# A graph layer on one core: bias shared by GpSimd and TensorE, setup tables reordered, the last sums closed on GpSimd, and the spread cut in two halves

### What does this kernel compute?

```python
# x (100000, 32) f32, src and dst (50000,) int32, dst sorted, edge_attr_2 (50000, 2) in 0..1
h = jnp.maximum(_layernorm(x, axis=-1), 0.0)
# basis (E, 9): products of two linear hats over a 3x3 grid, from edge_attr_2
messages = jnp.einsum('ek,ei,kio->eo', basis, h[src], weight)          # weight (9, 32, 32)
out = jnp.zeros((100000, 32)).at[dst].add(messages)
degree = jnp.zeros((100000,)).at[dst].add(1)
out = out / jnp.maximum(degree, 1.0)[:, None]
out = out + h @ root_w.T + root_b
return x + out
```

### What does the change do?

- Setup: the bias is loaded ahead of the weights, once more to all 128 partitions, and its VectorE preparation moves ahead of the weight preparation; the transpose of the root weights on TensorE and its copy on VectorE move behind the table work.
- For odd chunks the bias matmul on TensorE is gone. GpSimd adds the bias to the nodes in SBUF, 10 groups after the chunk's front, between its gathers.
- Chunks that close at step 96 or later (seven of them): VectorE writes the mean of all 16 blocks to SBUF, and GpSimd adds it to the nodes, after its last gather.
- The spread over eight maps becomes two instructions of four maps each; TensorE waits for each half ahead of the matmuls that read it. The centering of the next group, which stands ahead of them, waits for both halves.
- `rstd` and the degree move from SBUF to PSUM.

```diff
@@ setup, SyncE
                 load_rows(src_r[:], src, idx_rows_in)
+                sp.dma_start(bias_r[:], root_b ... .broadcast_to([3, C])).then_inc(bias_in, 16)
+                sp.dma_start(bias[:], root_b ... .broadcast_to([P, C])).then_inc(bias_all_in, 16)
                 for q in range(4):
                     sp.dma_start(w_c[q * C:(q + 1) * C, :, :], ...)
...
-                sp.dma_start(bias_r[:], root_b ... .broadcast_to([3, C])).then_inc(bias_in, 16)
@@ setup, VectorE
-                dve.wait_ge(root_up, 1)
-                nc.vector.tensor_copy(root_t[:], bank[3][:, 0:P])
-
                 dve.wait_ge(range_up, 1)
...
                 clear()
-                dve.wait_ge(bias_in, 16)
-                (eight small instructions that split the bias into bf16 parts; now ahead of the weights)
+                dve.wait_ge(root_up, 1)
+                nc.vector.tensor_copy(root_t[:], bank[3][:, 0:P]).then_inc(root_turned, 1)
@@ setup, TensorE
                 pe.wait_ge(consts_made, CONSTS)
-                pe.wait_ge(root_in, 4 * 16)
-                nc.tensor.transpose(bank[3][:, 0:P], root_bd[:], ident[:]).then_inc(root_up, 1)
                 pe.wait_ge(step_done, TABLE_STEPS + 1)
...
                 last.then_inc(tables_up, 1)
+                pe.wait_ge(root_in, 4 * 16)
+                nc.tensor.transpose(bank[3][:, 0:P], root_bd[:], ident[:]).then_inc(root_up, 1)
@@ GpSimd
+                        def add_bias(c):
+                            pool.wait_ge(T["summed"], c + 1)
+                            pool.wait_ge(bias_all_in, 16)
+                            nodes = node[c % RING][:].rearrange("p (b c) -> p b c", b=CB)
+                            nc.gpsimd.tensor_tensor(nodes, nodes, bias[:].unsqueeze(1).broadcast_to([P, CB, C]), ALU.add
+                                                    ).then_inc(T["pool_biased"], 1)
+                        def close_nodes(c):
+                            pool.wait_ge(T["mean"], c + 1)
+                            pool.wait_ge(T["pool_biased"], (c + 1) // 2)
+                            nc.gpsimd.tensor_tensor(node[c % RING][:], node[c % RING][:], means[c % 2][:], ALU.add
+                                                    ).then_inc(T["pool_closed"], 1)
                         for g in range(EARLY, GRP):
...
+                            for c in pool_biases_after(g):
+                                add_bias(c)
+                        for c in POOL_CLOSES:
+                            close_nodes(c)
@@ VectorE
-                            nc.vector.scalar_tensor_tensor(
-                                out=spread[g % 2][:, 1:K, :], in0=ps_xc.unsqueeze(1).broadcast_to([P, MAPS, P]),
-                                scalar=0.0, in1=maps[g % MAP_SLOTS][:], op0=ALU.max, op1=ALU.mult
-                            ).then_inc(S["spread_done"], 1)
+                            for half in range(2):
+                                k = slice(half * MAPS // 2, (half + 1) * MAPS // 2)
+                                nc.vector.scalar_tensor_tensor(
+                                    out=spread[g % 2][:, 1 + k.start:1 + k.stop, :],
+                                    in0=ps_xc.unsqueeze(1).broadcast_to([P, MAPS // 2, P]), scalar=0.0,
+                                    in1=maps[g % MAP_SLOTS][:, k, :], op0=ALU.max, op1=ALU.mult).then_inc(S["spread_done"], 1)
...
                         def add_root(c):
-                            dve.wait_ge(T["biased"], c + 1)
+                            dve.wait_ge(T["part"], c + 1)
+                            if not on_pool(c):
+                                dve.wait_ge(T["biased"], c // 2 + 1)
...
+                        def mean_for_pool(c):
+                            dve.wait_ge(T["rdeg"], c + 1)
+                            dve.wait_ge(T["summed"], c + 1)
+                            if c - 2 in POOL_CLOSES:
+                                dve.wait_ge(T["pool_closed"], c - 2 - POOL_CLOSES[0] + 1)
+                            nc.vector.tensor_tensor(blocks(means[c % 2][:], CB), sums_of(c)[:, :, 0:C],
+                                                    pv_deg.unsqueeze(2).broadcast_to([P, CB, C]), ALU.mult
+                                                    ).then_inc(T["mean"], 1)
...
                             if s in close:
-                                mean_message(close[s])
+                                if close[s] in POOL_CLOSES:
+                                    mean_for_pool(close[s])
+                                else:
+                                    mean_message(close[s])
...
-                            if s in close:
+                            if s in close and close[s] not in POOL_CLOSES:
                                 add_mean(close[s])
@@ TensorE
                         def center_rows(g):
                             if g >= 1:
-                                pe.wait_ge(S["spread_done"], g)
+                                pe.wait_ge(S["spread_done"], 2 * g)
...
-                            pe.wait_ge(S["spread_done"], g + 1)
                             for n, k in enumerate((MIDDLE,) + ORDER):
+                                if n in (1, 1 + MAPS // 2):
+                                    pe.wait_ge(S["spread_done"], 2 * g + 1 + n // 2 // 2)
                                 last = nc.tensor.matmul(...)
...
                             if 0 <= s - 1 < GRP:
                                 make_messages(s - 1)
-                            if s in summing:
+                            if s in summing and not on_pool(summing[s]):
                                 add_bias(summing[s])
```

More of the change, by code:

```diff
@@ L27 @@
 DIRECT = 15
+BIAS_LAG = 10
 FRONT_PACE = 2
@@ L115, in build_gnn @@
         quarter = sb("quarter", [P, C])
+        bias = sb("bias", [P, C])
         ones = sb("ones", [3, P], BF16)
@@ L140, in build_gnn @@
         bias_parted = sem("bias_parted")
+        bias_all_in = sem("bias_all_in")
         step_done = sem("step_done")
@@ L148, in build_gnn @@
         root_up = sem("root_up")
+        root_turned = sem("root_turned")
         early_in = [sem(f"early_in{g}") for g in range(EARLY)]
@@ L234, in load_tables @@
                 load_rows(src_r[:], src, idx_rows_in)
+                sp.dma_start(bias_r[:], root_b.rearrange("(a c) -> a c", a=1).broadcast_to([3, C])).then_inc(bias_in, 16)
+                sp.dma_start(bias[:], root_b.rearrange("(a c) -> a c", a=1).broadcast_to([P, C])).then_inc(bias_all_in, 16)
                 for q in range(4):
@@ L239, in load_tables @@
                     sp.dma_start(root_bd[b * C:(b + 1) * C, b * C:(b + 1) * C], root_w).then_inc(root_in, 16)
-                sp.dma_start(bias_r[:], root_b.rearrange("(a c) -> a c", a=1).broadcast_to([3, C])).then_inc(bias_in, 16)
                 sp.wait_ge(maps_made, 2)
@@ L329, in make_tables @@
                 nc.vector.tensor_scalar(below[:], bound[:], -1.0, None, ALU.add)
+                nc.vector.memset(ones[:], 1.0)
+                nc.vector.tensor_scalar(minus_first[:], col_f[0:3, :], 1.0, -1.0, ALU.min, ALU.mult)
+                nc.vector.tensor_scalar(minus_second[:], col_f[0:3, :], 2.0, -1.0, ALU.is_equal, ALU.mult)
                 def clear():
@@ L367, in make_tables @@
                                             maps_r[:, :, 2:4, :], ALU.mult).then_inc(maps_made, 1)
+                dve.wait_ge(bias_in, 16)
+                step(nc.vector.tensor_copy(bias_1[:], bias_r[:]))
+                step(nc.vector.tensor_tensor(bias_2[:], bias_r[:], bias_1[:], ALU.subtract))
+                step(nc.vector.tensor_copy(bias_3[:], bias_2[:]))
+                step(nc.vector.scalar_tensor_tensor(out=bias_r[:], in0=bias_1[:], scalar=minus_first[:, 0:1], in1=bias_r[:],
+                                                    op0=ALU.mult, op1=ALU.add))
+                step(nc.vector.scalar_tensor_tensor(out=bias_r[:], in0=bias_3[:], scalar=minus_second[:, 0:1], in1=bias_r[:],
+                                                    op0=ALU.mult, op1=ALU.add))
+                nc.vector.tensor_copy(bias_parts[:].rearrange("p (b c) -> p b c", b=CB),
+                                      bias_r[:].unsqueeze(1).broadcast_to([3, CB, C])).then_inc(bias_parted, 1)
                 dve.wait_ge(weights_in, 4 * 16)
@@ L456, in turn_tables @@
                 pe.wait_ge(bias_parted, 1)
+                pe.wait_ge(root_turned, 1)
             load_tables(nc.sync)
@@ L482, in build_gnn @@
             std = [tmp(f"std{s}", [P, GT]) for s in range(2)]
-            rstd = [tmp(f"rstd{s}", [P, GT]) for s in range(2)]
             scaled = [tmp(f"scaled{s}", [P, GT, MAX_WIN]) for s in range(2)]
@@ L486, in build_gnn @@
             placed = [tmp(f"placed{s}", [P, GT, MAX_WIN, CW]) for s in range(2)]
+            means = [tmp(f"means{s}", [P, CC]) for s in range(2)]
             nrelu = tmp("nrelu", [P, CC])
@@ L489, in build_gnn @@
             nrstd = [tmp(f"nrstd{s}", [P, CB]) for s in range(2)]
```

(52 more changed lines are left out.)

### What does the profiler show before the change?

How to read it: one execution, slowest core, us unless ns; L and a number is a source line. 1 busy time by engine, 2 the same in 40 slices (tenths; PEclk the granted TensorE clock), 3 DMA queues, 4 the chain that set the end, 5 groups by cost and what they waited for, 6 DMA issues and landing times. The chain is left out here.

```text
span 600.8 us, 14536 instructions
## 1 busy us (share of the span) xinstructions
PE 530.6 (88%) x4138; PEld 456.4 (76%) x4138; DVE 486.3 (81%) x1370; ACT 361.2 (60%) x1104; POOL 372.3 (62%) x398
## 2 busy tenths in 40 slices
PE   0259999999999999999999999999899998999971
PEld 0239898989888888988888887888677777778751
DVE  8636676777778878878898888898988989899986
ACT  6736767666766666666666655665555556555530
POOL 6777677777777677776777766666665666650000
PEclk9999999999999999999999999999999999999995
DMA  8898867677787777988789697788879678867524
GB/s 256 291 179 160 152 137 155 137 160 149 140 155 170 137 151 148 181 161 156 154 147 182 144 179 133 159 150 161 162 137 168 139 145 167 153 129 146 101 42 68
DMA packets 237012, 92.21 MB, mean 153 GB/s; under 512 B 216446, under 2 KB 222720, under 8 KB 236836
## 3 DMA queue, kind: packets, MB, share of 16 engines
q1 hardware_dynamic: 222194, 79.18, 64.6%
q0 software_dynamic: 12544, 6.45, 9.0%
q10 hardware_dynamic: 2196, 5.66, 3.0%
HBM read 71.58 MB, written 14.41 MB: 143 GB/s over the span
## 5 line engine op out<-in xcount | busy, mean ns | idle before, releaser
L155 POOL DMA_INDIRECT xg<-in_x_dram,src_idx x368 | 348.0, 946 | 155.6 <-issue 93.8
L911 PE MATMUL bank<-w_bd,spread 128*128 128x128 f32 x1764 | 219.0, 279 | 20.8 <-DVE placed L667 20.6
L911 PEld LDWEIGHTS bank<-w_bd,spread 128*128 128x128 f32 x1764 | 205.3, 192 | 29.3 <-DVE placed L667 28.5
L689 DVE TENSOR_TENSOR agg<-agg,bank 128x99 f32 (+4 forms) x392 | 114.4, 292 | 47.2 <-issue 12.4
L655 DVE SCALAR_TENSOR_TENSOR spread<-bank,maps 128x1024 f32<-128x1024 f32 x98 | 119.6, 1221 | 17.2 <-ACT spread L812 7.8
L835 ACT ACTIVATE onehot<-iota_row,minus_plane 128x128 f32<-128x128 f32 x392 | 126.4, 409 | 0.0
L923 PE MATMUL bank<-placed,onehot 128*128 128x198 f32 (+4 forms) x784 | 122.6, 298 | 2.8 <-DVE agg L689 2.7
L923 PEld LDWEIGHTS bank<-placed,onehot 128*128 128x128 f32 x784 | 106.5, 192 | 4.6 <-issue 2.7
L807 ACT ACTIVATE sq<-bank 128x128 f32<-128x128 f32 x98 | 27.2, 277 | 110.3 <-PE bank L893 110.3
L667 DVE TENSOR_TENSOR placed<-scaled,bank 128x384 f32<-128x384 f32 (+4 forms) x98 | 66.0, 674 | 0.6 <-PE bank L911 0.6
L709 DVE TENSOR_TENSOR node<-node,bank 128x512 f32<-128x512 f32 x49 | 33.6, 685 | 36.1 <-PE bank L970 36.1
(11 more groups left out here) (116 smaller groups left out, 543.0 us busy)
## 6 DMA issues: line engine op xcount, KB each, us to landing
maps<-basis_maps SPq DMA_DIRECT2D x392, 128.0 KB
node<-in_x_dram SPq DMA_DIRECT2D x48, 256.0 KB, 5.4
out_dram<-node SPq DMA_DIRECT2D x48, 256.0 KB, 3.5
xg<-in_x_dram,src_idx POOLq DMA_INDIRECT x368
agg<-zeros ACTq DMA_DIRECT2D x1, 5120.0 KB, 28.2
basis_maps<-maps_r SPq DMA_DIRECT2D x1, 1024.0 KB, 14.5
basis_maps<-maps_r SPq DMA_DIRECT2D x1, 512.0 KB, 10.9
attr_r<-in_edge_attr_dram ACTq DMA_DIRECT2D x1, 384.0 KB
```

The costliest lines, as they stand in the source:

```text
L155: return nc.gpsimd.indirect_dma_start(out=rows, out_offset=None, in_=x, in_offset=bass.IndirectOffsetOnAxis(idx, 0)).then_inc(landed, 16)
L689: nc.vector.tensor_tensor(a, a, ps_win[t][:, 0:win * CW], ALU.add).then_inc(S["win_added"], 1)
L911: last = nc.tensor.matmul(ps_msg[:, 0:GT * C], spread[g % 2][:, n, :], w_bd[:, k, :], start=(n == 0), stop=(n == K - 1))
```

### What were the times without the change?

| what | value |
|---|---|
| time, median of 3 runs | 605.88 us (603.65 to 607.49) |
| the profiled execution | 602.47 us, span 600.8 us |
| mean granted TensorE clock | 0.988 |
| TensorE matmul busy | 530.6 us (88%) |
| TensorE weight load busy | 456.4 us (76%) |
| VectorE busy | 486.3 us (81%) |
| ScalarE busy | 361.2 us (60%) |
| GpSimd busy | 372.3 us (62%) |

### What happened to the run time?

New time over old: 1.0109, so slower.

The changed kernel took 610.12 us (median of 10 runs, 609.31 to 611.91) against 603.51 us for the kernel before in the same comparison (10 runs). The ratio is 1.0109, 95% interval 1.0085 to 1.0134: slower by 1.1%, where 597 us and a gain were forecast. The profiled execution took 609.79 us, with a span of 608.1 us (600.8 us before). Medians take every run, while the ratios leave out runs over 1.5% above the fastest of their kernel, which here are two runs of the kernel with the weights ahead of the bias loads.

What follows compares the result with a forecast made beforehand. TensorE was taken to bound the early steps and VectorE the late ones and the end. Sum: 605.9 - 5 (bias) + 2.5 (spread) - 6 (closes) + 1 (final close) - 1.5 (setup) = 597 us, range 589 to 605 us.

Steps and rivals of the forecast that it cites:

- the spread cut in two: Late half, VectorE: saves nothing as the centering waits for both halves; costs perhaps 0.05 us a step, plus 2.5 us.
- The bias on GpSimd: First half, TensorE: 24 bias matmuls of 0.384 us leave, about 14 while TensorE bounds the step; minus 5 us.
- The setup: Before the loop: tables finish some 3 us sooner, but the first spread waits for the maps' load; minus 1.5 us.
- The end: Last closes: VectorE loses two instructions in each of seven, minus 6 us; the final close on GpSimd returns about 1 us.
- VectorE is the bound there: At the end: VectorE bounds the seven closes, so losing a 0.65 and a 0.25 us instruction gives minus 6 us.
- the slower final close: End of the run: the final close is slower on GpSimd than on VectorE, plus about 1 us.
- The rival: First half, GpSimd: additions of 3 us or more make gathers the bound, near 613 us; chance of slower 0.09.

### Why was the prediction wrong?

The forecast was 9 us less than the kernel before, and it came to 6.6 us more. (The sum set out from 605.9 us, the median of three runs; over ten runs the kernel before took 603.5 us.) Four terms of the sum can be compared with what the traces show, where "the loop" is the stretch from the first to the last of VectorE's transposes of the gathered rows, one in each step.

**The main cause of the outcome is the spread cut in two.** The prediction gave it 2.5 us in the late half of the run and called that all. With the spread put back whole and nothing else touched, the kernel took 599.58 us instead of 610.12 us, and the loop 9.7 us less. So with the spread whole the other parts together came out faster than the kernel before (603.5 us). The reasoning on its use was right: TensorE centers the next group ahead of the messages, and that centering waits for both halves, so the cut gives no message an earlier start. TensorE's waits ahead of the message matmuls (L968) in the changed kernel name VectorE's placing (L709), and the spread shows only ahead of the centering (L949):

```profile
PEld bank L968 <- DVE placed L709: 31.4, 47, 1.4
...
PE bank L968 <- DVE placed L709: 21.9, 33, 1.2
...
PEld bank L949 <- DVE spread L697: 15.7, 21, 1.3
```

What failed was the price, in two pieces:

- The cost in every step. Two instructions of 0.683 us replace one of 1.221 us. The pair ran from start to end in 1.28 us against 1.22 us, and the steps that VectorE bounds grew by 0.07 us. That is what is left of the 9.7 us beside the collision below, about 4 us where 2.5 us were forecast.
- **A collision that the prediction did not have at all: 5.6 us.** VectorE's instruction that closes the last block of a chunk reads two operands from SBUF (the sums and the nodes). Beside one of GpSimd's additions it took up to 1.86 us instead of 0.25 us. With the addend read from PSUM instead (which leaves the nodes out of one block in 16), the spread still cut, the same instruction took 0.24 us even beside an addition, and the loop got 5.6 us shorter. With no bias additions on GpSimd there was no long one either. All five ended 0.06 us behind the end of the addition, and none was a wait by semaphore, as the additions it asks for were long done. The cut matters here through time: it shifts VectorE by tenths of a microsecond, and the instruction fell on an addition five times in 42. With the spread whole it was held once. With the weights first and all closes on VectorE besides, it was held twice in 49. So this piece is the work of two parts of the change, and which steps it hits is a matter of phase, that is, of luck. The Trainium skill, in "SBUF — State Buffer", section "Who interferes with whom", says that a VectorE instruction with two SBUF inputs contends with a GpSimd instruction that reads SBUF. The trace agrees: the five held instructions of the loop had two such inputs, and beside the same additions no VectorE instruction of the loop with one was more than 0.1 us longer than usual.

**The bias on GpSimd: right in direction, undersized.** The prediction took 5 us off, for the 14 of 24 matmuls (0.385 us each) that leave while TensorE is full. With every bias back on TensorE the loop took 542.7 us; with the bias on GpSimd and the collision gone (the addend from PSUM, the spread cut in both) it took 534.2 us. That is 8.5 us, near the 9.2 us of all 24, and 1.5 us of it came behind step 46, so the late steps gained too. In the changed kernel as it was, only 2.9 us of it was left (539.7 us); the 5.6 us of the collision are the rest.

**The setup: the sign was wrong.** The prediction read the wait for the root weights at 20.60 us, saw that reordering takes it away, and counted minus 1.5 us. It did not ask what the two loads of the bias, placed ahead of the weights, do to the weights. SyncE's four issues of the weights began at 4.72 us instead of 4.01 us and took 4.32 us instead of 1.96 us, and VectorE, which takes its work in order, waited for them until 27.51 us instead of 17.72 us with the tables behind that wait. Those two loads alone, put into the kernel before, raised the time by 0.9% (ratio 1.0088), with 4.1 to 4.3 us left in every later step. The weights ahead of the bias loads in the changed kernel brought the first step 6.9 us forward, of which 2.8 us lasted (its runs took near 599.5 us or 606.4 to 609.4 us, against 609.3 to 611.9 us). The rest went into waits of the first steps, 6.11 us for the maps and 5.75 us for the first nodes; the prediction had named the one for the maps. But even without the delay its minus 1.5 us weren't there. With the weights first the first transpose was 3.6 us earlier than in the kernel before, and steps 3 to 5 were still 0.3 to 0.5 us later. Why 0.7 us of delay costs the weights nearly 10 us isn't settled. A fill of zeros of 5.1 MB is issued by ScalarE at 4.23 us, which is behind the first weight load of the kernel before and ahead of all in the changed one. That fits, but it was not tried.

**The end: minus 5 us net was forecast, and it came to plus 2.6 us.** The seven closes did lose instructions on VectorE, but the stretch from the last transpose to the last close took 24.8 us against 25.0 us before. With all closes back on VectorE it took 25.2 us. So the step that failed was "VectorE is the bound there", by which each instruction gone was worth its duration. The 0.65 us addition of the mean had stood between two of the additions of windows to `agg`. In the last steps of the loop this looks so, first in the kernel before, then in the changed one:

```profile
585.86 0.36 DVE L689 TENSOR_TENSOR agg<-agg,bank 128x198 f32 x1 [0.21 <-DVE agg L689]
...
586.14 0.65 DVE L744 TENSOR_TENSOR node<-node,bank 128x480 f32<-128x480 f32 x1
...
586.70 0.35 DVE L689 TENSOR_TENSOR agg<-agg,bank 128x198 f32 x1
```

```profile
591.11 0.36 DVE L731 TENSOR_TENSOR agg<-agg,bank 128x198 f32 x1 [0.21 <-DVE agg L731]
...
591.68 0.36 DVE L731 TENSOR_TENSOR agg<-agg,bank 128x198 f32 x1 [0.21 <-DVE agg L731]
```

The two additions to `agg` moved from 0.84 to 0.57 us apart, as the second now waits 0.21 us for the first: 0.27 us saved, not 0.65. Two losses took back about 1 us. In step 99 VectorE's load of four window starts took 1.05 us instead of 0.34 us, which isn't explained (with closes on GpSimd such a load took 0.7 us or more near there in all five kernels, with closes on VectorE 0.35 us at most), and GpSimd's last bias addition stood in front of its first close and held it to 582.13 us, which delayed a mean by 0.27 us.

Behind the last close the program then took 8.1 us to end, where it took 5.3 us before. With closes on VectorE it took 5.3 to 5.7 us (four kernels), with closes on GpSimd 8.1 us (five kernels). The difference is mostly GpSimd's drain, the instruction by which it ends its part of the loop: 7.93 us from 598.70 us on, 6.6 us beyond the end of its last addition, while SyncE stood ready at 604.3 us. That costs 2.4 us, which the prediction's 1 us for the slower final close did not hold. With the closes back on VectorE the drain was over long before, and the kernel took 607.70 us, 2.4 us less.

**The rival was not what happened.** The prediction named gathers that GpSimd can't issue in time, if an addition took 3 us or more. An addition took 1.28 us, where half of that was expected, and in the changed kernel VectorE shows no idle time ahead of any of its 98 transposes. GpSimd was full from 90 to 330 us, with 48 or 49 instructions in every 60 us and 1.25 us from one gather to the next, but its lead held.

With the spread whole, the weights first and all closes on VectorE, and only the bias still on GpSimd, the kernel took 592.25 us, ratio 0.9818 to the kernel before (0.9772 to 0.9865). By the profiles the start lost 3.4 us, the spread 9.7 us and the end 2.6 us, and the bias gained 8.5 us: 7.2 us together, against the 7.3 us by which the span grew. Against the forecast the end is off by as much as the spread (7.6 and 7.2 us), the setup by 4.9 us, and the bias by 3.5 us the other way.

### What carries over to other kernels?

Work moved to GpSimd is paid for at VectorE's instructions with two SBUF inputs: list these before moving anything, and give each a PSUM operand if one is to be had. Work that GpSimd does last holds the end of the program for its drain, here 6.6 us beyond the last addition. Before cutting an instruction so that its reader may start earlier, look at what the reader does just ahead; if that waits for the whole, the cut only adds. And a small load placed ahead of a load that others wait for isn't small: compare the time from issue to landing of what stands behind it.

### What did the hardware show that was not expected?

- The long instruction was longer than the addition that it met: 1.79 us from 199.34 us on, beside an addition drawn from 199.78 to 201.07 us. VectorE started first by the trace and was held all the same. A lead of 0.28 to 0.52 us was held in nine cases (three kernels), one of 0.93 us, with the spread whole, was not. A hold that begins before the drawn start of the addition would fit; drawn spans on GpSimd are rough, so this isn't shown.
- A `tensor_scalar` of 72 columns with one SBUF input did it too, behind the loop: at 598.81 us it took 1.25 us, beside the last close on GpSimd, and it too ended 0.05 us behind it, while its neighbours took 0.18 us.

```profile
598.74 1.27 POOL L592 TENSOR_TENSOR node<-node,means 128x512 f32<-128x512 f32 x1 [0.18 <-DVE means L790]
598.81 1.25 DVE L853 TENSOR_SCALAR base_row<-base_row 1x72 int32<-1x72 int32 x1
```

- The gathers on GpSimd, 0.95 us each, did nothing of the kind: they run nearly all the time, and no instruction of that line was above 0.29 us in the kernel before.
